# Edge stage of a graph network: GpSimd's gathers and scatters in rows of four DMAs, each behind a product of TensorE

## The edit

Only GpSimd's order of waits and issues changes. The second table's four gathers now form one row of their own behind the group's first second-layer product (`s_L1`), in place of two ahead of and two behind the first low part (`s_lo2`). The four first-table gathers also wait for the third of the four third-layer products (`s_L2`) that PE makes for group j-2 in turn j-1. The four scatters also wait for the first third-layer product of group j-1, made in the same turn j. In the last two turns, where no group is left for PE, GpSimd waits for one message ahead of each scatter in place of all four ahead of the first.

```diff
                 def body(t):
 
+                    if t.has(-2) and t.has(1):
+                        pool.wait_ge(s_L2, t.group(-2) * GC + 3)
                     if t.has(3):
                         pool.wait_ge(s_idx, t.group(3) + 1)
                         wait(pool, s_add, (t.group(3) - 1) * GC)
                         stand_alone(pool, s_up)
                         for c in range(GC):
                             gather(t, c, p_tab, 0, p_in)
-                        for c in range(2):
-                            gather(t, c, q_tab, 1, q_in)
                     if t.has(0):
-                        pool.wait_ge(s_lo2, H2T * t.group(0) + 1)
+                        pool.wait_ge(s_L1, H2T * t.group(0) + 1)
                         stand_alone(pool, s_up)
                     if t.has(3):
-                        for c in range(2, GC):
+                        for c in range(GC):
                             gather(t, c, q_tab, 1, q_in)
+                    ending = isinstance(t.it, int) and t.group(0) >= G
                     if t.has(-2):
                         pool.wait_ge(s_place, t.group(-2) + 1)
-                        pool.wait_ge(s_msg, (t.group(-2) + 1) * GC)
-                        stand_alone(pool, s_up)
+                        if not ending:
+                            if t.has(-1):
+                                pool.wait_ge(s_L2, t.group(-1) * GC + 1)
+                            pool.wait_ge(s_msg, (t.group(-2) + 1) * GC)
+                            stand_alone(pool, s_up)
                         for c in range(GC):
+                            if ending:
+                                pool.wait_ge(s_msg, t.group(-2) * GC + c + 1)
+                                stand_alone(pool, s_up)
                             scatter(t, c)
```

## What the kernel has to compute

```
h = concatenate([x[src], x[dst]], axis=-1)      # 53125 x 512
h = tanh(h @ W0 + b0)                           # 416
h = tanh(h @ W1 + b1)                           # 324
h = h @ W2 + b2                                 # 256
h = h * (edge_attr @ Wg)                        # the gate
x = layernorm(x + segment_mean(h, src, 3125))
x = layernorm(x + gcn(x)); x = layernorm(x + sage(x)); x = layernorm(x + last(x))
```

## The kernel as it stood

| | us |
|---|---|
| median of three runs | 3955.67 (3951.06 to 3974.92) |
| the profiled execution | 3978.21, span 3976.5 |
| PE busy | 3373.6 (85%) |
| VectorE busy | 2155.9 (54%) |
| ScalarE busy | 1569.0 (39%) |
| GpSimd busy | 1337.9 (34%) |

### Profiler output for the unedited kernel

The page is one execution under the profiler, slowest core; times in us unless marked ns, Lnnn a source line. Parts: engine busy times, 40 slices in busy tenths (PEclk is TensorE's granted clock), DMA queues, the critical chain, the costliest instruction groups (busy, mean ns, idle before and its releaser), DMA issues. The chain is left out here.

```text
span 3976.5 us, 68517 instructions
## 1 busy us (share of the span) xinstructions
PE 3373.6 (85%) x19276; PEld 2846.7 (72%) x19278; DVE 2155.9 (54%) x5404; ACT 1569.0 (39%) x3210; POOL 1337.9 (34%) x1410
## 2 busy tenths in 40 slices
PE   7678777887787787877787788999999999999999
PEld 6456566666666666666666666777788899999888
DVE  7555555555565655555655566889934411114422
ACT  2344444444444444444434444777611111111244
POOL 2545455555555555555554542222200000000000
PEclk9788899888888888888888889999999999999999
DMA  4433333333333333333333335888865566666465
GB/s 157 136 109 114 112 110 116 113 113 110 116 109 117 106 116 113 116 110 116 109 116 105 110 102 161 259 247 264 255 216 175 185 207 212 208 211 209 152 209 167
DMA packets 288342, 605.45 MB, mean 152 GB/s; under 512 B 38577, under 2 KB 195850, under 8 KB 288266
## 3 DMA queue, kind: packets, MB, share of 16 engines
q1 hardware_dynamic: 170848, 321.14, 26.0%
q0 software_dynamic: 73216, 232.67, 19.3%
q10 hardware_dynamic: 44202, 50.63, 3.8%
HBM read 493.97 MB, written 110.32 MB: 152 GB/s over the span
## 5 line engine op out<-in xcount | busy, mean ns | idle before, releaser
L991 PE MATMUL bank<-ring,parts 128*128 128x320 f32 x4000 | 643.0, 316 | 5.5 <-issue 2.6
L617 POOL DMA_INDIRECT q_in<-q_tab,gidx x416 | 397.2, 955 | 647.4 <-DVE hidden2l L860 547.4
L991 PEld LDWEIGHTS bank<-ring,parts 128*128 128x128 f32 x4000 | 596.5, 188 | 16.4 <-issue 10.9
L672 PE MATMUL bank<-w2h,hidden2h 108*128 108x256 f32 x1248 | 436.1, 349 | 185.2 <-issue 107.2
L617 POOL DMA_INDIRECT p_in<-p_tab,gidx x416 | 399.8, 961 | 313.1 <-DVE R_buf L830 176.9
L666 PE MATMUL bank<-ident,R_buf 128*128 128x128 f32 x1664 | 260.8, 294 | 286.7 <-DVE hidden1h L848 257.6
L899 DVE TENSOR_TENSOR rows_out<-bank,R_buf 128x256 f32<-128x256 f32 x416 | 170.1, 422 | 598.6 <-ACT R_buf L791 358.9
L624 POOL DMA_INDIRECT msgs<-rows_out,sidx x416 | 416.3, 1001 | 162.0 <-issue 143.4
L791 ACT COPY R_buf<-bank 128x256 f32<-128x256 f32 x416 | 150.0, 376 | 807.3 <-remote 545.6
L666 PEld LDWEIGHTS bank<-ident,R_buf 128*128 128x128 f32 x1664 | 212.8, 152 | 338.8 <-issue 311.0
L672 PE MATMUL bank<-hidden1h,w1h 128*108 128x512 f32 x936 | 438.4, 468 | 11.6 <-DVE hidden2l L860 9.8
(11 more groups left out here) (243 smaller groups left out, 6216.0 us busy)
## 6 DMA issues: line engine op xcount, KB each, us to landing
ring<-counts SPq DMA_DIRECT2D x250, 800.0 KB, 4.3
R_buf<-msgs SPq DMA_DIRECT2D x544, 130.0 KB, 2.9
counts<-cells ACTq DMA_DIRECT2D x125, 320.0 KB, 3.3
eT<-in_edge_T SPq DMA_DIRECT2D x104, 256.0 KB
p_in<-p_tab,gidx POOLq DMA_INDIRECT x416
q_in<-q_tab,gidx POOLq DMA_INDIRECT x416
msgs<-rows_out,sidx POOLq DMA_INDIRECT x416
p_tab<-p_out SPq DMA_DIRECT2D x25, 208.0 KB, 1.9
```

Source lines behind the costliest of these rows:

```text
L617: pool.indirect_dma_start(out=rows_in[:, z, c], out_offset=None, in_=tab[:], in_offset=bass.IndirectOffsetOnAxis(ap=gidx[:, z, which, c:c ...
L672: pe.matmul(out, lh.bitcast(F32R), rh.bitcast(F32R), start=first, stop=False)
L991: mm = pe.matmul(banks[q][:, 0:NW], part[:, TB * i + a, h * P:(h + 1) * P].bitcast(dt), ring[:, slot, a].bitcast(dt), start=first and x == ...
```

## Timing with the edit

Change in run time: -6.3%.

The changed kernel took 3716.61 us (median of four runs, 3707.35 to 3781.92), the kernel before 3962.03 us beside it: a ratio of 0.9371, 95% interval 0.9337 to 0.9406, so 6.3% faster. The forecast was 3680 us. Ratios here are of fast runs alone: some executions fall in a slower state, as the one of 3781.92 us did, while the medians count every run.

What follows compares the result with a forecast made beforehand. It took the edge stage to be held by PE signals arriving late during long rows of indirect DMAs. A turn of about 19.6 us, 2.6 us less, times 104 saves 275 us: 3680 us, between 3450 and 3930.

Steps and rivals of the forecast that it cites:

- 5.4 us of slack in a turn: Edge stage: an average turn of 22.2 us against 16.85 us from one-hot to one-hot; some 560 us over 104 turns.
- 2.6 us of it back: Edge stage: the turn was expected to shorten by 2.6 us, to about 19.6 us.
- the 275 us in the forecast: Edge stage: the total saving expected, given as 2.6 us a turn times 104 turns.
- the standstill that the forecast read: Edge stage: last gate product ended at 1195.48 us, ScalarE copied it at 1202.43; PE lost 225.8 us waiting for hidden rows.
- The 5.5 us a turn that ScalarE waited with no engine named: Edge stage: ScalarE's wait, 495.8 us over the stretch, placed at the copy of the turn's last gate product.
- Rows of six cut to rows of four: Edge stage: GpSimd's rows of six DMAs become four, about 5.0 us at 1.26 us apiece, letting held signals through in between.
- the turn that the forecast read: Edge stage: the turn whose last gate product ended at 1195.48 us, with GpSimd's row of six gathers ending at 1200.15.
- A shortened hold, not none: Edge stage, last gate product: its signal still held, but for less time, as the gather row still starts ahead of it.
- The slower way that the forecast feared: Edge stage: three rows each end with a 2.3 us tail; 23.8 us a turn, 4120 us total; chance of slower 0.13.
- The waits of the last two turns: End of the edge stage: a wait for each scatter, claimed to be worth a few us at most.

## Review

### Why the prediction was right

Each turn makes four third-layer products. The last matmul of each, the gate product, gives the gate, and ScalarE copies it out when PE's counter `s_L2` has moved. The copy is late by the time that passes after the product's end, or after ScalarE's instruction before if that ended later. A run is a series of GpSimd's DMAs with gaps under 0.6 us.

The main cause: while GpSimd issues indirect DMAs one behind the other for more than some 3 to 4 us, what PE signals reaches the others late, and the chain that runs from the last gate product of a turn over ScalarE and VectorE back to PE stood still for it. The change puts waits on PE's own products between GpSimd's rows. The last gate copy of a turn was 2.51 us late on average and is 0.19 us late now, PE is idle for 2.70 us a turn in place of 4.66, and the edge stage, from the first gather to the last, takes 1978.2 us in place of 2244.6. That is 266 of the 269 us between the two profiled spans (3976.5 and 3707.1 us). These measurements carry it:

- One more wait in the kernel before, with no DMA moved, took 124 of the 266 us (2120.3 us from the first gather to the last). A gain that came from earlier gathers could not show there.
- With half of every gathered row fetched, 144.06 MB in GpSimd's queue in place of 232.67, the stage took 2243.4 us, as before. The traffic is not the cause.
- Before, gate products that ended while GpSimd was idle or less than 4 us into a run of DMAs were read within 0.14 us on average, those that ended 4 to 6 us into one 2.39 us late, and later ones 3.11 us late. Second-layer products were late earlier in a run: 40 that ended 3 to 4 us into one, with ScalarE ready, were read 2.59 us late on average, 45 that ended under 3 us into one 0.04 us.
- In the kernel before, hardly anything waited for gathered rows, so bringing them earlier had little to give. The list for the first table's tile shows, over the whole run, what VectorE's sums waited for from the gathers and what PE waited for from the sums (us, times):

```profile
  DMA q_in<-q_tab,gidx: 7.7, 4
...
  PE bank L666: 2.2, 1
```

That it is the signal and not a slow ScalarE shows in the trace of the kernel before: SyncE waits for the same counter of PE's, and its load started with ScalarE's copy (1202.43 us), 7 us after the product had ended:

```profile
1202.50 0.33 SPq L607 DMA_DIRECT2D eT<-in_edge_T  x1
```

PE itself ran on for half of these 7 us, until 1199.22 us, when it lacked the rows that ScalarE and VectorE had to make. The trace's record of the counter's changes agrees over the whole stage: in all 78 cases in which a gate copy began over 1.5 us late while ScalarE stood ready, the counter had changed at most 0.10 us before. The change itself came late, and was then read at once.

Point by point:

- The size. The forecast saw 5.4 us of slack in a turn and expected 2.6 us of it back; measured by first to last gather it was (2244.6 - 1978.2) / 103 = 2.59 us. The 2.6 us were chosen and not worked out from a row, so that they came out this close is luck. (2.6 us in 104 turns are 270 us and not the 275 us in the forecast, which changes nothing.)
- The forecast put all of that down to waiting. Of the 2.85 us by which turns in the middle of the stage are shorter, 1.96 are PE's idle time; the other 0.88 go with the granted clock, on average 0.95 in place of 0.87, for the same matmuls. It had no term for the clock. In the kernel before, the standstill that the forecast read brought a slower clock behind it. PE was idle from 1199.22 to 1205.52 us; the granted clock was still 1.00 (2.4 GHz) in the first of these stretches and 0.50 (1.2 GHz) in the second (columns: PE, PE's weight loads, VectorE, ScalarE, GpSimd, granted clock, DMA share, GB/s), and the same kind of matmul took 0.63 us and, a microsecond later, 0.39 us again:

```profile
1199.00:1202.00 3.00, 0.21 (x1) 0.00 (x0) 0.00 (x0) 0.00 (x0) 0.95 (x1) 1.00 0.56 169
1205.50:1207.00 1.50, 1.48 (x6) 1.37 (x7) 1.46 (x4) 1.14 (x3) 0.00 (x0) 0.50 0.00 0
```

```profile
1208.11 0.63 PE L673 MATMUL bank<-hidden1l,w1h 128*108 128x512 f32 x1
...
1209.25 0.39 PE L673 MATMUL bank<-hidden1l,w1h 128*108 128x512 f32 x1
```

- The 5.5 us a turn that ScalarE waited with no engine named were read as the hold at the turn's last gate product. That product was 2.51 us late; all four together were 4.72 us late a turn (0.46 + 1.38 + 0.37 + 2.51).
- "Rows of six cut to rows of four" was the wrong picture of how the waits help: four DMAs at 1.26 us last longer than the 3 to 4 us after which signals came late. Before, rows ran into each other: in the turn that the forecast read, GpSimd issued twelve DMAs in a run from 1185.15 to 1200.15 us, and scatters and gathers had only the usual 0.30 us between them:

```profile
1185.15 0.94 POOL L617 DMA_INDIRECT q_in<-q_tab,gidx  x1 [3.69 <-DVE hidden2l L860]
...
1191.61 0.97 POOL L624 DMA_INDIRECT msgs<-rows_out,sidx  x1 [0.30 <-issue]
1192.89 0.99 POOL L617 DMA_INDIRECT p_in<-p_tab,gidx  x1 [0.30 <-issue]
```

  After, rows still join, 71% of the DMAs lie in runs of more than six (49% before), and the runs are 6.2 DMAs long on average against 7.8. What differs is that a run holds a gate that can't be passed before PE's signals are through; gate products that end over 6 us into a run are now 0.25 us late on average.
- A shortened hold, not none, was expected at the last gate product: it is nearly none there, because that product now ends early in a row. What stayed is elsewhere: the second gate product is late by 1.59 us (1.38 before).
- The slower way that the forecast feared, in which each row of DMAs would end with a tail of 2.3 us, did not come: the last gate product is late by 0.19 us.
- The waits of the last two turns gave 3 us at most, as expected.

How the parts add up is only partly settled. The second table's four gathers behind the second-layer product, with neither of the other waits, give 155.5 of the 266 us; the waits of the first table's gathers and of the scatters together give the rest, 111 us, or 81 us against a second kernel with the changed order (2008.3 us; it and the kernels named next also assert the bounds of two tables in the stage behind). Either of these two alone loses: without the gathers' wait the whole kernel took 3924.0 us, without the scatters' 3937.3 us, and with neither 3883.4 us. The traces show that the lateness then moves to the place that has no gate (1.59 us at the last gate product without the gathers' wait, 2.84 us at the second without the scatters'). Why one gate costs more than none was not tried further.

The lateness of the four gate products, summed, does not order these kernels by time: 5.50 us a turn with neither wait, 3.95 us without the scatters' wait, 2.62 us without the gathers', and 4.72 us in the slower kernel before. What counts is which product is late. With neither wait the last gate product is 0.17 us late and the second one 3.50 us; PE's wait for the hidden rows behind the last one fell from 2.51 us a turn to 0.27, while its wait for the messages rose from 0.75 to 1.56 us.

### What to carry to other kernels

When an engine starts late and the trace names a product that had ended microseconds before, look at what GpSimd was issuing: a long run of indirect DMAs can be the cause although GpSimd is on no chain of waits. Break such runs with a wait on the engine whose signals are late, at the points where others wait for it, and read lateness product by product, since one gate alone may only move it. Repeat the profile before putting a few tens of microseconds down to an edit: the same order in the edge stage differed by 30 us between two profiles.

### What the runs showed of the hardware

PE's signals came up to 8.7 us late at a gate copy in the kernel before, while signals from ScalarE to VectorE passed at once in the same places. Among the gate products that ended more than 4 us into a run of GpSimd's DMAs and for which ScalarE stood ready, 112, the copy started 2.83 us later on average. Among the gate copies that ended there and for which VectorE stood ready, 57, the message started 0.03 us later, in each of them. In the run of twelve DMAs that began at 1185.15 us, for example, the copy of the third gate product ends at 1193.16 + 0.37 = 1193.53 us and VectorE's message starts 0.03 us later:

```profile
1193.16 0.37 ACT L791 COPY R_buf<-bank 128x256 f32<-128x256 f32 x1 [4.23 <-PE bank L705]
...
1193.56 0.42 DVE L899 TENSOR_TENSOR rows_out<-bank,R_buf 128x256 f32<-128x256 f32 x1 [1.29 <-ACT R_buf L791]
```

What on the chip delays PE's signals can't be seen in these traces.

The profile's record of an indirect DMA is no measure of its bytes: its median was 948 ns with whole rows and with half rows. The Trainium skill says so on the page "Perfetto Trace Analysis", in the section "DMA Instruction — SWDGE (GPSIMD)": the profiler's end for such a DMA is when the descriptors have been generated, and not when the data have moved. This case's trace agrees, with the same 948 ns at 232.67 and at 144.06 MB.
